# Expert stage in 128-slot tiles on rings of four, with the bias inside W1

### Which function is being tuned?

```python
xn = layernorm(x)
x = x + attention(xn) + experts(xn)

# experts, on T = 4096 rows
logits = xf @ Wr + br                                  # 128 -> 8
topk_logits, topk_idx = top_k(logits, 2)
gates = softmax(topk_logits, axis=1)
h = relu(einsum('td,edh->teh', xf, W1) + b1)           # 128 -> 512, 8 experts
y = einsum('teh,eho->teo', h, W2) + b2                 # 512 -> 128
out = einsum('te,teo->to', dense_gates, y)
```

### Which lines change?

A tile has 128 slots, so there are 71 tiles in place of 39; rows, hidden parts and the PSUM of `up` are on rings of four, the PSUM of `down` has two banks. Column 127 of the normalised rows becomes a constant 1 (it follows from the others, as a normalised row sums to zero): row 127 of W1 is subtracted from the other rows by GpSimd, b1 is loaded in its place, and Wr and br are treated in the same way by two matmuls ahead of the router. With the bias in the product, ACT's one relu pass out of PSUM gives the high fp16 part, and DVE's one pass out of PSUM, max(up, 0) - high, the low part. Two more loads bring row 127 of each expert's W1, repeated over the partitions.

```diff
-SUB = 2
-TS = SUB * P
+TS = P
+RING = 4
...
-LOADS = (0, 3, 9, 19, 29, MOE_TILES)
+LOADS = (0, 6, 18, 36, 54, MOE_TILES)
...
+        def up_bank(t):
+
+            return bank[(2, 3, 4, 1)[t % RING]]
+
+        def rows_bank(t):
+
+            return bank[(0, 5)[t % 2]]
+
+        def y_bank(t):
+
+            return bank[6 + t % 2][:, 0:D]
...
-            sp.dma_start(W1raw, w1.rearrange("e d h -> d e h")).then_inc(s_w, 16)
+            for h, rows in enumerate(LAST_W1):
+                sp.dma_start(rows[0:D - 1], bass.AP(w1.tensor, (h * E // 2 * D + D - 1) * HID,
+                                                    [[0, D - 1], [D * HID, E // 2], [1, HID]])).then_inc(s_w1, 16)
+            sp.dma_start(W1raw[0:D - 1], w1.rearrange("e d h -> d e h")[0:D - 1]).then_inc(s_w1, 16)
+            sp.dma_start(W1raw[D - 1:D], b1.unsqueeze(0)).then_inc(s_w1, 16)
...
+            pool.wait_ge(s_w1, 16 * 4)
+            for e in range(E):
+                h = e * 2 // E
+                last = G.tensor_tensor(W1raw[0:D - 1, e, :], W1raw[0:D - 1, e, :],
+                                       LAST_W1[h][0:D - 1, e - h * E // 2, :], ALU.subtract)
+            last.then_inc(s_w1s, 1)
             pool.wait_ge(s_gates, 1)
...
-            for t in range(MOE_TILES * SUB):
-                if t % SUB == 0:
-                    pool.wait_ge(m_y, t // SUB + 1)
+            for t in range(MOE_TILES):
+                pool.wait_ge(m_y, t + 1)
                 nc.gpsimd.indirect_dma_start(
...
+            act.wait_ge(s_wrf, 1)
+            nc.scalar.copy(WrS[:], bank[6][:, 0:E]).then_inc(s_wrc, 1)
...
-                for c in range(HCH):
-                    last = nc.scalar.activation(Hf[:, u, c * TS:(c + 1) * TS], up_bank(u, c), ACT.Relu,
-                                                bias=b1s[:, ds(e, 1), c:c + 1].rearrange("p a c -> p (a c)"))
-                last.then_inc(m_h, 1)
+            def hidden_hi(t):
                 act.wait_ge(m_up, t + 1)
+                wait(act, m_down, t - RING + 1)
+                nc.scalar.activation(Hs[:, t % RING, 0, :], up_bank(t)[:], ACT.Relu).then_inc(m_hi, 1)
...
-                V.tensor_copy(Hs[:, u, 0, :], Hf[:, u, :]).then_inc(s_hi16, 1)
-                dve.wait_ge(s_hi16, t + 1)
-                V.tensor_tensor(Hs[:, u, 1, :], Hf[:, u, :], Hs[:, u, 0, :], ALU.subtract).then_inc(m_split, 1)
+            def hidden_lo(t):
+                dve.wait_ge(m_hi, t + 1)
+                V.scalar_tensor_tensor(Hs[:, t % RING, 1, :], up_bank(t)[:], 0.0, Hs[:, t % RING, 0, :],
+                                       ALU.max, ALU.subtract).then_inc(m_lo, 1)
...
-                V.tensor_tensor(y, y, spread(slot_tile(SLOT_ROWS, t)[:, :, D + 1:D + 2], 2, D), ALU.mult).then_inc(m_y, 1)
+                V.tensor_scalar(y, y, SLOT_ROWS[:, t, D + 1:D + 2], None, ALU.mult).then_inc(m_y, 1)
...
             for t in range(MOE_TILES):
+                if live(t + 2, MOE_TILES):
+                    hidden_lo(t + 2)
                 result(t)
-                if live(t + 2, MOE_TILES):
-                    split(t + 2)
...
+            pe.wait_ge(s_router_w, 32)
+            mm(bank[6][:, 0:E], shift[:], Wr_sb[:], start=True, stop=False)
+            mm(bank[6][:, 0:E], last_row[0:1, :], br_row[0:1, :], start=False, stop=True).then_inc(s_wrf, 1)
...
             for t in range(2, MOE_TILES + 2):
-                if live(t + 1, MOE_TILES):
-                    rows(t + 1)
+                if live(t + 2, MOE_TILES):
+                    rows(t + 2)
                 if live(t, MOE_TILES):
                     up(t)
                 down(t - 2)
```

More of the change, by code:

```diff
@@ L72, in program @@
         X = sb("X", [P, NT, D])
-        SLOT_ROWS = sb("SLOT_ROWS", [P, ROOM * SUB, ROWW])
+        SLOT_ROWS = sb("SLOT_ROWS", [P, ROOM, ROWW])
         XS = SLOT_ROWS[:, 0:TOPK * NT, :].rearrange("p (k t) w -> p k t w", k=TOPK)
@@ L76, in program @@
             "p (k t d) -> p k t d", k=TOPK, d=D)
-        WRAW = sb("WRAW", [P, ROOM * SUB * D])
+        WRAW = sb("WRAW", [P, 10240])
         W1raw = WRAW[:, 0:E * HID].rearrange("p (e h) -> p e h", e=E)
         W2raw = WRAW[:, E * HID:2 * E * HID].rearrange("p (e h) -> p e h", e=E)
-        YT = WRAW[:, :].rearrange("p (t d) -> p t d", d=D)
+        YT = WRAW[:, 0:ROOM * D].rearrange("p (t d) -> p t d", d=D)
         W1h, W1l = sb("W1h", [P, E, HCH, P], f16), sb("W1l", [P, E, HCH, P], f16)
         W2h, W2l = sb("W2h", [P, E, HCH, D], f16), sb("W2l", [P, E, HCH, D], f16)
+        LAST_W1 = [w[:, :, :, :].rearrange("p e c a -> p (e c a)").bitcast(f32).rearrange(
+            "p (e h) -> p e h", h=HID) for w in (W2h, W2l)]
         PREFILL = sb("PREFILL", [P, PRE, ROWW])
@@ L107, in program @@
         SLOTM = TMP[:, CH * 5 // 2:CH * 7 // 2]
-        Hf = KFflat.rearrange("p (u n) -> p u n", u=2)
-        Hs = QFflat.bitcast(f16).rearrange("p (u s n) -> p u s n", u=2, s=2)
+        Hs = KFflat.bitcast(f16).rearrange("p (u s n) -> p u s n", u=RING, s=2)
         bo_rep = sb("bo_rep", [P, D])
@@ L116, in program @@
         Wq_sb, Wk_sb, Wv_sb, Wo_sb = (sb(n, [P, D]) for n in ("Wq_sb", "Wk_sb", "Wv_sb", "Wo_sb"))
-        Wr_sb, br_sb = sb("Wr_sb", [P, E]), sb("br_sb", [P, E])
+        Wr_sb, WrS = sb("Wr_sb", [P, E]), sb("WrS", [P, E])
+        br_row = sb("br_row", [P, E])
         R_sb = sb("R_sb", [P, M])
         bqk_sb = sb("bqk_sb", [P, 2])
-        b1_sb, b1s = sb("b1_sb", [P, E, HCH]), sb("b1s", [P, E, HCH])
         b2_sb = sb("b2_sb", [P, E, D])
@@ L148, in program @@
         O_sb, OT_sb = sb("O_sb", [P, NJ * NC, HC * HD]), sb("OT_sb", [P, NJ * P])
-        mx1, mx2, mx3 = sb("mx1", [P, 4]), sb("mx2", [P, 4]), sb("mx3", [P, 3])
+        mx1, mx2, mx3 = sb("mx1", [P, 4]), sb("mx2", [P, 4]), sb("mx3", [P, 2])
         m3, m3b = sb("m3", [P, 1]), sb("m3b", [P, P])
@@ L154, in program @@
         neg1 = sb("neg1", [P, 1])
-        XTS = sb("XTS", [P, 2, TS])
+        XTS = sb("XTS", [P, RING, TS])
         bank = [ctx.enter_context(nc.psum_tensor(f"bank{i}", [P, 512], f32)) for i in range(8)]
@@ L162, in program @@
         psOut = psO[:, 0:NJ * NC * KVW].rearrange("p (c w) -> p c w", w=KVW)
-        s_router_w, s_early, s_late, s_w = (sem(n) for n in (
-            "router_weights", "early_weights", "late_weights", "expert_weights"))
+        s_router_w, s_early, s_late, s_w1, s_w2 = (sem(n) for n in (
+            "router_weights", "early_weights", "late_weights", "expert_w1", "expert_w2"))
+        s_wrf, s_wrc, s_w1s = sem("router_shifted"), sem("router_shifted_copied"), sem("w1_shifted")
         s_x = [sem(f"x_chunk{i}") for i in range(4)]
@@ L191, in program @@
         m_yraw = sem("y_ungated")
-        (m_T, m_xT, m_up, m_h, m_split, m_down, m_y) = (sem(n) for n in (
-            "slot_rows_transposed", "slot_rows_copied", "up_done", "hidden_ready", "hidden_split",
+        (m_T, m_xT, m_up, m_hi, m_lo, m_down, m_y) = (sem(n) for n in (
+            "slot_rows_transposed", "slot_rows_copied", "up_done", "hidden_hi_ready", "hidden_lo_ready",
             "down_done", "y_ready"))
@@ L198, in program @@
         s_yb = [sem(f"y_back{i}") for i in range(OUT_CHUNKS)]
-        s_fin, s_comb, s_norm, s_hi16 = sem("chunk_combined"), sem("tile_combined"), sem("norm_step"), sem("hidden_hi")
+        s_fin, s_comb, s_norm = sem("chunk_combined"), sem("tile_combined"), sem("norm_step")
         s_out = sem("out_written")
@@ L267, in _ @@
             for i, (a, b) in enumerate(zip(LOADS, LOADS[1:])):
-                sp.dma_start(SLOT_ROWS[:, a * SUB:b * SUB, :], slots[:, a * SUB:b * SUB]).then_inc(s_load[i], 16)
-            sp.wait_ge(s_ysc, 16 * MOE_TILES * SUB)
+                sp.dma_start(SLOT_ROWS[:, a:b, :], slots[:, a:b]).then_inc(s_load[i], 16)
+            sp.wait_ge(s_ysc, 16 * MOE_TILES)
             yv = y_dram.rearrange("(k p t) d -> p k t d", k=TOPK, p=P)
@@ L294, in keep @@
                                              pattern=pattern, channel_multiplier=mult))
-            for t in (ident, upper, ones, ones32, bd_mask, head_mask, VA, XA):
+            for t in (ident, upper, ones, ones32, bd_mask, head_mask, VA, XA, XN):
                 nc.gpsimd.memset(t[:], 1.0)
@@ L358, in _ @@
         def _(act):
-            for dst, src in ((Wr_sb[:], wr), (br_sb[:], br.partition_broadcast(P))):
+            for dst, src in ((Wr_sb[:], wr), (br_row[0:1, :], br.unsqueeze(0))):
                 act.dma_start(dst, src).then_inc(s_router_w, 16)
@@ L459, in gate_exp, with copy_rows @@
                 dup(2)
-            def copy_rows(t, u):
+            def copy_rows(t):
                 act.wait_ge(m_T, t + 1)
[L463 to L467, removed]
+                wait(act, m_up, t - RING + 1)
+                nc.scalar.copy(XTS[:, t % RING, :], rows_bank(t)[:, 0:TS]).then_inc(m_xT, 1)
+            def hidden_hi(t):
                 act.wait_ge(m_up, t + 1)
-                wait(act, m_split, t - 1)
-                for c in range(HCH):
```

(118 more changed lines are left out.)

11 lines of the change are left out of this document (2 added, 9 removed).

### What did one profiled run look like?

How to read it: one execution, slowest core, us unless ns; L and a number is a source line. 1 busy time by engine, 2 the same in 40 slices (tenths; PEclk the granted TensorE clock), 3 DMA queues, 4 the chain that set the end, 5 groups by cost and what they waited for, 6 DMA issues and landing times.

```text
span 324.1 us, 8404 instructions
## 1 busy us (share of the span) xinstructions
PE 274.7 (85%) x2700; PEld 255.2 (79%) x2701; DVE 261.9 (81%) x536; ACT 164.4 (51%) x357; POOL 165.9 (51%) x187
## 2 busy tenths in 40 slices
PE   0396899899999999999998899999999999994000
PEld 0226898899999999999998699999999999994000
DVE  2746859989988988888778399999999999996084
ACT  0316428555444436666684556666666666561000
POOL 7106000001777777787700047787787787777200
PEclk9999999999999999999999999999999999999555
DMA  5999900000111111111179701111111111010399
GB/s 183 301 379 298 378 8 1 2 0 3 55 54 49 58 49 52 50 51 49 49 190 296 177 10 51 42 35 52 44 46 51 44 51 41 33 51 6 113 340 324
DMA packets 28822, 32.94 MB, mean 102 GB/s; under 512 B 5218, under 2 KB 19944, under 8 KB 28786
## 3 DMA queue, kind: packets, MB, share of 16 engines
q1 hardware_dynamic: 21616, 23.10, 22.4%
q0 software_dynamic: 4544, 8.47, 7.5%
q10 hardware_dynamic: 2626, 0.90, 1.2%
HBM read 16.57 MB, written 16.79 MB: 103 GB/s over the span
## 4 chain that ended last, share of the span: by engine, by line
PE 45%; DVE 35%; issue 8%; DMA 4%; ACTq 2%; ACT 1%; POOL 1%; DVEq 1%; POOLq 0%; SPq 0%
PE bank L877 15%; DVE QF L773 12%; DVE QF L771 8%; PE bank L915 6%; PE bank L957 6%; DVE WRAW L804 6%; PE bank L867 3%; PE bank L964 2%; PE bank L858 2%; DMA SLOT_ROWS<-expert_results 2%; ACTq L364 2%; DVE X L824 1%; DMA bo_rep<-in_L_attn_bo 1%; POOL expert_results L352 1%; DVE X L822 1%
## 5 line engine op out<-in xcount | busy, mean ns | idle before, releaser
L352 POOL DMA_INDIRECT expert_results<-WRAW,SLOT_ROWS x78 | 88.3, 1132 | 51.5 <-DVE WRAW L807 39.3
L345 POOL DMA_INDIRECT slot_rows<-SLOT_ROWS,slot_i x64 | 63.9, 999 | 65.7 <-issue 65.7
L471 ACT ACTIVATE KF<-bank,b1s 128x256 f32<-128x256 f32 x156 | 61.3, 476 | 39.7 <-PE bank L1032 39.1
L1045 PE MATMUL bank<-W2h,QF 128*128 x312 | 54.8, 219 | 1.6 <-DVE QF L773 1.6
L1046 PE MATMUL bank<-W2l,QF 128*128 x312 | 54.7, 219 | 0.0
L1047 PE MATMUL bank<-W2h,QF 128*128 x312 | 54.7, 219 | 0.0
L773 DVE TENSOR_TENSOR QF<-KF,QF 128x1024 f16<-128x1024 f32 x39 | 47.8, 1225 | 1.4
L915 PEld LDWEIGHTS bank<-VA,KF 128*128 128x128 f32 x256 | 42.8, 190 | 4.9 <-DVE W2l L656 1.0
L1030 PE MATMUL bank<-XTS,W1l 128*128 128x256 f16 x156 | 42.5, 273 | 0.0
L1032 PE MATMUL bank<-XTS,W1h 128*128 128x256 f16 x156 | 42.5, 273 | 0.0
L1031 PE MATMUL bank<-XTS,W1h 128*128 128x256 f16 x156 | 42.5, 273 | 0.0
(11 more groups left out here) (188 smaller groups left out, 630.9 us busy)
## 6 DMA issues: line engine op xcount, KB each, us to landing
slot_rows<-PREFILL SPq DMA_DIRECT2D x20, 260.0 KB, 3.1
WRAW<-in_L_ffn_W SPq DMA_DIRECT2D x2, 2048.0 KB, 12.9
SLOT_ROWS<-expert_results SPq DMA_DIRECT2D x16, 256.0 KB, 6.0
SLOT_ROWS<-slot_rows SPq DMA_DIRECT2D x3, 1300.0 KB, 14.1
X<-in_L_attn_x SPq DMA_DIRECT2D x4, 512.0 KB, 8.1
out<-X SPq DMA_DIRECT2D x8, 256.0 KB, 6.0
expert_results<-WRAW,SLOT_ROWS POOLq DMA_INDIRECT x78
slot_rows<-SLOT_ROWS,slot_i POOLq DMA_INDIRECT x64, 2.3
```

The costliest lines, as they stand in the source:

```text
L345: nc.gpsimd.indirect_dma_start(rows_dram, bass.IndirectOffsetOnAxis(ap=slot_i[:, c:c + 1], axis=0), XS[:, c // NT, c % NT, :], None).then_ ...
L352: nc.gpsimd.indirect_dma_start(y_dram, bass.IndirectOffsetOnAxis(ap=ids[:, t, D:D + 1], axis=0), YT[:, t, :], None, bounds_check=NO_ROW - ...
L471: last = nc.scalar.activation(Hf[:, u, c * TS:(c + 1) * TS], up_bank(u, c), ACT.Relu, bias=b1s[:, ds(e, 1), c:c + 1].rearrange("p a c -> p ...
L1045: mm(to, hl, hi, start=(c == 0), stop=False)
```

### How long did it take before?

| | before |
|---|---|
| time, median of 3 runs | 329.41 us (328.19 to 334.74) |
| profiled execution | 325.89 us, its span 324.1 us |
| PE busy | 274.7 us (85% of the span) |
| DVE busy | 261.9 us (81%) |
| ACT busy | 164.4 us (51%) |
| POOL busy | 165.9 us (51%) |
| chain that ended last | PE 45%, DVE 35%, issue 8%, DMA 4% |
| granted PE clock, mean | 0.964 |

### What was expected?

TensorE was taken to bound the expert stage, VectorE now behind it, at a period of 1.48 us. 329.4 - 7 (expert stage) - 1.5 (drain) + 1.5 (start) gave about 322 us, between 314 and 331.

### Faster or slower?

The kernel now needs 58.0% more time.

| | before | after |
|---|---|---|
| time, median | 328.8 us | 518.11 us |
| ratio to before | 1 | 1.5797 (95% interval 1.5714 to 1.588) |
| profiled execution / its span | 325.89 / 324.1 us | 516.93 / 515.2 us |
| PE busy | 274.7 us (85%) | 341.3 us (66%) |
| DVE busy | 261.9 us (81%) | 249.1 us (48%) |

The ratio is that of the fast executions; one of the four of the changed kernel, 526.96 us at a mean granted clock of 0.807, is a slow one.

A forecast was written before the change was run, and what follows sets the result against it.

The forecast's parts named there:

- 7 us saved in the expert stage: Expert stage: 71 tiles at a period of 1.48 us make 105 us, against about 112 before; 7 us saved.
- 1.5 in the drain: End of the kernel: the last tile is half as long, saving 1.5 us.
- The step of the period: Expert stage: TensorE's 2.87 us per 256-slot tile halves to 1.43 per 128 slots; period 1.48 us expected.
- The cost at the start: Token preparation and ahead of the router: eight GpSimd subtractions, two small matmuls and a copy lose an estimated 1.5 us.
- the router's small additions: Ahead of the router: two small matmuls and a copy, priced within the 1.5 us lost.
- VectorE's work: Expert stage: one PSUM pass replaces cast and subtraction; about 1.35 us a tile with gaps, behind TensorE.
- ScalarE's: Expert stage: ScalarE writes fp16 at once and stays under 1.1 us a tile.
- The rival of the prediction: Expert stage: GpSimd's scatter takes 1.6 us with its gap, 71 end no earlier, time 331 us; slower overall 0.13.

### Why was the prediction wrong?

The prediction said 322 us: 7 us saved in the expert stage, 1.5 in the drain, 1.5 lost at the start. It was 518.

**The main cause: the loads over 127 partitions.** The prediction counted the added subtractions, matmuls and copy, but gave the three reshaped loads of W1 no term at all. They run through one DMA engine: a share of 0.07 of sixteen, 25 GB/s, 164.7 us of waiting on GpSimd for 4.16 MB, where a load of 2048 KB over 128 partitions landed in 18.0 us. VectorE, which needs W1 for its scales, stood still for 127.4 us, and PE came back at half its clock, which cost 11.2 us more: together all but some 2 of the 140.7 us by which attention ends later. With the three loads over all 128 partitions, and b1 written over the last row afterwards, the kernel took 385 to 404 us; and the kernel before, given only a W1 load cut into 127 partitions and one, went from 328 to 379.3 in its one execution. The Trainium skill's page "DMA: Bandwidth & Descriptors" states in "Why a DMA increments its semaphore by 16 and not by 1" that a DMA is spread over the largest number of engines up to 16 that divides the size of the slowest dimension on both sides, with 127 partitions as its example for one engine. The trace agrees: a DMA share of 0.07, about one engine of sixteen.

**The step of the period failed too: 2.35 us, not 1.48.** The prediction halved PE's 2.87 us of a 256-slot tile. The matmuls do halve: with the experts' addresses fixed, a tile took 1.45 us, and the kernel with good loads went from 385 to 404 us down to 323 to 343. What does not halve is the register arithmetic for the addresses of the tile's weights: 18 instructions a tile in both kernels. With 18 a tile took 2.35 us, with 10 it took 1.51 or 1.54 (left in the first layer or in the second). So eight of them cost about 0.10 us each, and the other ten next to nothing over the 1.45 us that a tile takes without any: the longer of the two, PE's stream of instructions or its matmuls, sets the pace. By an estimate from these numbers the 18 take 1.8 of the 2.35 us and the 26 matmuls of the stream the other 0.55; in a 256-slot tile the stream is then 1.8 + 0.55 x 40/26, about 2.6 us, beside 40 matmuls that take 2.87, and hidden. The run bears that out: with fixed addresses the kernel before stayed at 1.005 of its time. The row of PE "busy 80.00 of 80" could not show this. It said that the array had work, not how much slack the instruction stream had left. To its last matmul the stage took 165.3 us in place of 112.4: it lost 53 us where 7 were to be gained. With good loads and fixed addresses, routing left out, it took 103.0, a gain of 9.

**The cost at the start was mis-sized.** Eight subtractions of 1.3 us or more on GpSimd were priced with the router's small additions at 1.5 us. With good loads they took 10.8 us, in the middle of VectorE's search for the two best experts, and stretched its passes there (0.60 to 1.61 us, two of 0.60 together to 2.38). PE waited 2.0 us for VectorE, and its granted clock was 0.50 from 60 to 100 us. In the four kernels that ran them so, attention was 11 to 27 us late by its middle. Cut to one column each, with addresses fixed and good loads, they left it 0.2 us late and the clock of that stretch at 1.00, and the kernel took 315 to 319 us in four of five executions, where it had taken 323 to 343. This shows that the subtractions cause the delay; that the clock fell because PE waited is only the order in which things happened, and not shown. The router's small additions cost nothing that the trace shows: in the changed kernel the steps ahead of the stall start 0.4 us early. The Trainium skill's page "SBUF — State Buffer", section "Who interferes with whom", states that VectorE shares one pair of SBUF ports with GpSimd: passes with two inputs in SBUF, beside a GpSimd instruction that reads SBUF, and the two-port modes contend, reductions do not. The trace agrees where it can be read: beside the subtractions a reduction of the search (at 56.81 us) takes 0.41 us, 0.42 ahead of them, and a pass with one input in PSUM its usual time, while a pass with both inputs in SBUF goes from 0.42 to 1.38 us. In the changed kernel itself this cost was not paid, because VectorE stood waiting while the subtractions ran.

**What held.** VectorE's work fell as said, to 0.69 + 0.35 + 0.29 = 1.33 us a tile (forecast 1.35), ScalarE's to 0.60 + 0.26 = 0.86 (forecast under 1.1), and the drain was shorter: from the last matmul to the last scatter 2.4 us in place of 4.7, 1.5 less having been forecast. The rival of the prediction, a scatter of 1.6 us with its gap, did not come: each of the 71 took 0.98 us, with a gap of 0.30 where two stood back to back. With good loads, fixed addresses and no wide subtraction the kernel, which then leaves out the routing and most of the shift of W1, took 318.9 us, 0.974 of the kernel before. So the sum over the engines' passes was about right, and it left out the loads, the instruction stream and the size of the disturbance at the start, which decided the outcome.

### What carries over to other kernels?

Read the partition count of every reshaped DMA before anything else in a diff: dropping one row of 128 turned 2 MB from some 18 us into about 80, and a full load followed by an overwrite of the one row avoids it. Before halving a tile whose operands are addressed by registers, count PE's instructions per tile as well as its columns: what is paid once per tile, here 18 register instructions, is hidden only while the matmuls last longer than PE's whole stream of instructions. And work that is moved to an idle GpSimd is not free where VectorE is on the path, as here.

### What did the runs show of the hardware that was not expected?

Of 18 register instructions among 26 matmuls, the eight that were taken out first had cost about 0.10 us each on PE, twice the 0.055 us pace of 128-column matmuls; the ten that were left cost under 0.01 us each. PE still reads as 68 of 70 us busy in such a stretch, since matmuls overlap and each is shown as 0.22 us long: the count of matmuls in a window (773 for 1257) tells it, the busy share does not.

After the stall of 127 us PE stayed at half the granted clock from 208.9 to 233.3 us, although it was busy for all but 0.04 us of that time. In the kernel with good loads, waits of 2.0 us in all for VectorE near 56 us were followed by half the clock from 57.2 to 108.4 us, with PE busy for 50.95 of these 51.2.
